# Hard attention: the marks of sixteen units split 5 to 11 between GpSimd and ScalarE, in place of 3 to 5 of eight

### What is the reference?

```python
Q = (x @ WQ.T).reshape(n, HEADS, HEAD_DIM).transpose(1, 0, 2)   # n 2048, HEADS 8, HEAD_DIM 32
K = (x @ WK.T).reshape(n, HEADS, HEAD_DIM).transpose(1, 0, 2)
V = (x @ WV.T).reshape(n, HEADS, HEAD_DIM).transpose(1, 0, 2)
energy = Q @ we.T + be
attn = jnp.einsum('hqd,hkd->hqk', Q, K) * SCALING + energy
attn = attn + jnp.where(adj > 0, 0.0, -jnp.inf)
attn = jax.nn.softmax(attn, axis=-1)
hard = (attn == jnp.max(attn, axis=-1, keepdims=True)).astype(jnp.float32) / HEADS
out = jnp.einsum('hqk,hkd->hqd', hard, V)
```

### Which lines change?

The pattern that says who marks a unit gets a period of sixteen units. POOL marked units 0, 4, 6, 8, 12, 14 of sixteen and now marks 0, 4, 6, 9, 13; ACT marks the rest. The eleven units of ACT are 1, 2, 3, 5, 7, 8, 10, 11, 12, 14, 15. The order of the other work on every engine stays.

```diff
-    ON_ACT, ON_POOL = (1, 2, 3, 5, 7), (0, 4, 6)
+    PERIOD = 2 * H
+    ON_POOL = (0, 4, 6, 9, 13)
+    ON_ACT = tuple(k for k in range(PERIOD) if k not in ON_POOL)
...
-            if k % H in heads:
-                return sem, len(heads) * (2 * i + k // H) + list(heads).index(k % H) + 1
+            if k % PERIOD in heads:
+                return sem, len(heads) * (i + k // PERIOD) + list(heads).index(k % PERIOD) + 1
...
             for n in range(NT * H):
-                if n % H in ON_POOL:
+                if n % PERIOD in ON_POOL:
                     pool.wait_ge(maxed, 2 * n + 2)
...
-                own = n % H in ON_ACT
+                own = n % PERIOD in ON_ACT
...
-                if n >= 1 and (n - 1) % H in ON_ACT:
+                if n >= 1 and (n - 1) % PERIOD in ON_ACT:
                     mark(n - 1)
```

### Where does the old version spend its time?

How to read it: one execution, slowest core, us unless ns; L and a number is a source line. 1 busy time by engine, 2 the same in 40 slices (tenths; PEclk the granted TensorE clock), 3 DMA queues, 4 the chain that set the end, 5 groups by cost and what they waited for, 6 DMA issues and landing times. The chain is left out here.

```text
span 2097.8 us, 35267 instructions
## 1 busy us (share of the span) xinstructions
PE 1814.8 (87%) x14464; PEld 996.3 (47%) x14464; DVE 1025.9 (49%) x1771; ACT 868.4 (41%) x895; POOL 349.3 (17%) x81
## 2 busy tenths in 40 slices
PE   5369997598999999999999999999999477777776
PEld 4249897254444444444444444444444334444444
DVE  5779987736022212222122212221222869999997
ACT  5649984302111321122112211221113357888887
POOL 1000000000000000000000000000000008999996
PEclk9579999699999999999999999999999689999999
DMA  8411110200000000000000000000000050000000
GB/s 305 175 67 43 44 43 2 89 1 4 1 0 1 1 1 1 1 1 1 1 1 1 1 1 1 1 1 1 0 1 1 16 121 4 9 5 5 8 5 8
DMA packets 17264, 50.72 MB, mean 24 GB/s; under 512 B 3689, under 2 KB 11497, under 8 KB 13801
## 3 DMA queue, kind: packets, MB, share of 16 engines
q1 hardware_dynamic: 17136, 48.85, 6.9%
HBM read 36.91 MB, written 5.64 MB: 20 GB/s over the span
## 5 line engine op out<-in xcount | busy, mean ns | idle before, releaser
L900 PE MATMUL psum<-arena 128*128 128x512 fp8e4 x2816 | 615.4, 380 | 9.6 <-DVE arena L1383 7.5
L1276 PE MATMUL psum<-arena 128*128 128x512 f16 x2160 | 487.0, 380 | 0.0
L900 PEld LDWEIGHTS psum<-arena 128*128 128x128 f16 x2816 | 275.4, 98 | 342.3 <-issue 14.7
L1793 DVE CUSTOM_DVE_ANT_0 arena<-psum,arena 128x1024 f32<-128x1024 f32 x256 | 313.3, 1252 | 29.8 <-issue 24.6
L1276 PEld LDWEIGHTS psum<-arena 128*128 128x128 f16 x2160 | 201.5, 98 | 253.7 <-issue 27.2
L1383 DVE SCALAR_TENSOR_TENSOR arena<-psum,arena 128x512 f16<-128x512 f32 x80 | 55.3, 692 | 458.7 <-ACT arena L1473 458.7
L1840 POOL TENSOR_SCALAR arena<-arena 128x2048 uint8<-128x2048 f32 x48 | 260.8, 5441 | 90.0 <-DVE arena L1793 89.7
L403 POOL PARTITION_ALL_REDUCE scales<-scales x5 | 1.8, 358 | 1577.6 <-DVE scales L385 1577.6
L1482 ACT ACTIVATE arena<-psum,arena,scales 128x512 f32<-128x512 f32 x120 | 93.3, 777 | 368.6 <-PE psum L1276 368.6
L1683 PE MATMUL psum<-arena 128*128 128x512 f16 x512 | 155.5, 390 | 94.1 <-DVE arena L1793 89.3
L1473 ACT ACTIVATE arena<-psum 128x512 f16<-128x512 f32 x80 | 47.8, 597 | 386.4 <-PE psum L900 386.4
(11 more groups left out here) (191 smaller groups left out, 1677.9 us busy)
## 6 DMA issues: line engine op xcount, KB each, us to landing
arena<-in_adj_dram SPq DMA_DIRECT2D x16, 1024.0 KB, 6.4
arena<-s_rows_dram SPq DMA_DIRECT2D x8, 1024.0 KB, 4.8
arena<-arena SPq DMA_DIRECT2D x48, 128.0 KB, 2.3
parts_dram<-arena SPq DMA_DIRECT2D x1, 3392.0 KB, 11.5
arena<-parts_dram SPq DMA_DIRECT2D x1, 3392.0 KB, 13.5
arena<-in_L_WgT_dram SPq DMA_DIRECT2D x1, 2304.0 KB, 14.7
arena<-in_x_dram SPq DMA_DIRECT2D x1, 2048.0 KB, 10.4
out_dram<-arena SPq DMA_DIRECT2D x16, 128.0 KB, 1.7
```

What stands on the lines that cost most here:

```text
L900: mm = nc.tensor.matmul(c.psum[:, bank, :], values[:, j, k * P:(k + 1) * P], moving[b // FT][:, j, chunk * CH:(chunk + 1) * CH], start=(j ...
L1276: mm = nc.tensor.matmul(bank, mp[b][:, k, g * P:(g + 1) * P], mov, start=False, stop=(last and n == total))
L1793: nc.vector.tensor_tensor_reduce(scores[:, k % 4, at], c.psum[:, 2 * half:2 * half + 2, :].rearrange("p b n -> p (b n)"), mask[:, (k // H) ...
```

### What were the times without the change?

| | |
|---|---|
| time, median of 3 (lowest to highest) | 2102.03 us (2100.78 to 2102.46) |
| the profiled execution: its time, its span | 2099.71 us, 2097.8 us |
| the units of the last layer | from about 1725 to 2092 us of the span |
| L1793 on DVE, half a unit | x256, mean 1252 ns |
| L1840 on POOL, a mark | x48, mean 5441 ns |
| L1833 on POOL, a clip of the mask | x14, mean 5442 ns |
| L1896 on ACT, a mark | x80, mean 2004 ns |
| L1887 on ACT, a keep | x128, mean 1025 ns |
| PE, of one unit: half of the scores, turn, take | 0.60, 0.61, 0.63 us |
| busy between 1795 and 1840 us: PE, DVE, ACT, POOL | 32.14, 40.93, 37.96, 43.43 of 45 us |

### Did it help?

The kernel now needs 2.2% more time.

The changed kernel takes 2148.27 us (median of five runs; 2146.03 to 2151.66) against 2101.2 us (median of five) of the kernel before, timed beside it on the same chip. The ratio is 1.0225, with a 95% interval of 1.0211 to 1.0239: slower by 47 us. The forecast was 2152 us, with a range of 2134 to 2172. The profiled execution has a span of 2145.9 us, 48.1 us more than before. The diff adds two lines, so that L1793 of before is L1795 here, L1833 is L1835, L1840 is L1842, L1877 is L1879, L1887 is L1889, L1896 is L1898, L1683 is L1685, L1697 is L1699 and L1709 is L1711.

The account below looks back on a forecast made before the run. The prediction took DVE to bound the layer and summed 2102 + 38 (POOL's order at the boundary) + 14 (PE's clock) - 2 (shorter tail) = 2152 us, range 2134 to 2172.

Parts of the forecast that it names:

- the clip and mark of unit 9 delay DVE by 5.5 us in seven iterations, 38 us: At the boundary between an iteration's two tiles, POOL clips before marking unit 9; DVE begins unit 13 5.5 us later: 38 us.
- the clock may fall during the wait: PE idles about 5 us per boundary; a fall to 1.2 GHz adds 2 to 4 us each, up to 28, taken as 14.
- ACT has room for one mark more: ACT gets one more mark of 2.0 us in sixteen units, which fits ACT's window.
- a shorter tail gives back 1 to 2 us: The shorter tail gives back 1 to 2 us, entered as minus 2 in the sum.
- POOL's relief could give about 2090 us: Rival: four score buffers hide the late clip and mark, DVE's 0.86 us per tile could go; faster by over 0.2%: 0.03.

### Why was the prediction right in its main mechanism and its total, and where its terms were off?

The kernel became slower by 47 us because POOL reaches the mark of unit 9 (the comparison of its scores with their maximum) too late. Before, POOL marked unit 8 while ACT still built the next tile's mask; now unit 8 is ACT's and unit 9 is POOL's. POOL works in program order: at the boundary between the two tiles of an iteration of sixteen units the clip, POOL's last step on that mask, stands ahead of unit 9. POOL idled 3.13 us there until ACT had made the mask, clipped for 5.43 us, and began the mark 6.3 us after the unit was ready. PE turns (transposes) the marks of unit 9 before it takes (multiplies with the values) unit 8 and makes the scores of unit 13, so it stood idle for 5.34 us, and DVE, the bound of the layer, got the scores 6.13 us late. With the clip moved behind the mark of unit 9, and nothing else changed, the kernel took 2103.9 us in place of 2148.27 us, and DVE's waits for scores fell from 48.1 to 5.2 us.

PE's order is not the only thing that held DVE. The code also starts unit 13 on DVE only when unit 9 is marked, as the two share one of four score buffers. DVE was free at 1866.77 and unit 9 was marked at 1869.91, so that some 3.1 of the 6.13 us would stand whatever PE's order were. This is read from the code and the trace; no run changed PE's order.

The Trainium skill's page "TensorE: Matmul & The Clock Gate" (section "Architectural detail: the array is 16× 32×32, not 1× 128×128") states that the queues of ACT and DVE are strictly first in, first out, and GpSimd's too, for each of its cores. The trace agrees for POOL: it stood idle at the clip until 1859.06, though unit 9 had been ready since 1858.15.

Point by point:

- **That the clip and mark of unit 9 delay DVE by 5.5 us in seven iterations, 38 us.** Right in mechanism, a little high. Sixteen units took 51.24 us against 44.76 us, so 6.48 us more. With PE kept at work by repeated matmuls, so that its clock stayed full, they took 50.01 us: 1.23 us are the clock, and 5.25 us, or 37 us in seven, compare with the forecast. The difference lies in the part of PE: the forecast let DVE begin about 2.2 us after the mark of unit 9, and with the clock full it began 1.77 us after it, as turn, take and scores overlap a little. With the clip behind unit 9 sixteen units took 45.05 us, so that 0.3 of the 5.25 us are not POOL's order; 4.95 us are, 35 us in seven.
- **That the clock may fall during the wait: 2 to 4 us per boundary at an even chance, 14 us.** The term was mis-sized. PE's wait recurs in all seven iterations (37.4 us in seven waits), and in the one read closely the clock stood at 0.50 after 5 us of idling; but it costs 1.23 us each, 8.6 us in all. With eight repeats of a finished take put into the wait the kernel took 2139.24 us and had the clock at 1.00. The forecast's own price for a fall that is sure would have been 14 to 28 us; halving it for the even chance brought it near by luck. The size was off because only the work between the turn of unit 9 and the first scores of unit 13 lies on DVE's path: turn and take took 1.04 and 1.06 us in place of 0.61 and 0.63 us. What PE did slowly behind them was hidden under DVE's passes and the output of a tile, and after 1876 the clock was full again.
- **That ACT has room for one mark more.** Nearly right. With five marks on POOL, but units 12 and 14 in place of 9 and 13, and eleven on ACT, the kernel took 2102.9 us (ratio 1.0011, 1.0001 to 1.0021). What the forecast put at nothing is 0.3 us per iteration, 2 us in seven. The trace suggests ACT's extra mark: at the boundary ACT does both halves of the mask, keeps (copies of turned marks) and now unit 8's mark in a row, and PE's turn of unit 8 waits 0.31 us for it.
- **That a shorter tail gives back 1 to 2 us.** Wrong, and of the other sign: it costs about 2 us. The forecast named no path for this gain. POOL's last mark does end sooner, 0.6 us ahead of DVE's last maximum in place of 2.9 us behind it. But units 14 and 15 are now both ACT's, and in ACT's order both marks stand ahead of the keep of unit 13. In the timeline of the kernel before, DVE's last maximum is done at 2084.87 and this keep begins 2.03 us later:
```profile
2084.99 2.00 ACT L1896 ACTIVATE arena<-arena 128x2048 uint8<-128x2048 f32 x1 [0.58 <-DVE arena L1793]
...
2086.90 1.00 ACT L1887 ACTIVATE arena<-psum 128x1024 uint16<-128x1024 uint16 x1
```
  In that of the changed kernel it is done at 2131.02, and the keep begins 3.22 us later:
```profile
2130.45 3.88 ACT L1898 ACTIVATE arena<-arena 128x2048 uint8<-128x2048 f32 x2
...
2134.24 1.01 ACT L1889 ACTIVATE arena<-psum 128x1024 uint16<-128x1024 uint16 x1
2135.39 1.01 PE L1699 MATMUL psum<-arena 128*128 128x64 f16 x16 [3.62 <-ACT arena L1889]
```
  PE then idled 3.62 us and ran the rest of the tail slowly, its turn of the last unit but one at 1.04 us where it took 0.65 us. So DVE idles 11.48 us ahead of its last output in the changed kernel, against 9.53 us before:
```profile
2094.49 0.48 DVE L1808 SCALAR_TENSOR_TENSOR arena<-psum,arena 128x256 f32<-128x256 f32 x1 [9.53 <-PE psum L1697]
...
2142.58 0.48 DVE L1810 SCALAR_TENSOR_TENSOR arena<-psum,arena 128x256 f32<-128x256 f32 x1 [11.48 <-PE psum L1699]
```
  The two other splits bear this out. With units 12 and 14 on POOL, so that POOL keeps unit 14, it idles 9.49 us, as before; with only the clip moved, units 14 and 15 both on ACT, it is 11.48 us again:
```profile
2099.70 0.48 DVE L1810 SCALAR_TENSOR_TENSOR arena<-psum,arena 128x256 f32<-128x256 f32 x1 [9.49 <-PE psum L1699]
...
2097.37 0.48 DVE L1810 SCALAR_TENSOR_TENSOR arena<-psum,arena 128x256 f32<-128x256 f32 x1 [11.48 <-PE psum L1699]
```
- **That, were the wait hidden, POOL's relief could give about 2090 us.** Neither half came. DVE would have needed unit 9's mark at 1866.77, 8.6 us after the unit was ready, and POOL needed 11.8 us, so four score buffers did not hide it. And where the wait was taken away, the lighter POOL gained nothing: 2103.9 us with the clip moved and 2102.9 us with units 12 and 14 on POOL, against 2100.06 us before.

In sum the forecast had 38 + 14 - 2 = 50 us. The runs and traces show 34.7 us of POOL's order, 8.6 of clock, 2.0 of the remainder put down to ACT, 2.0 of tail and 0.7 ahead of the layer, 48.0 of the 48.1 us between the two spans. The mechanism was understood; that the total came out so close is in part luck, as terms that were too high met terms that were left out or had the wrong sign.

### What carries over to other kernels?

When work is moved between engines, a lower load says nothing about when each piece comes: list what stands ahead of it in its new engine's order, and what that waits for. Here POOL's busy time fell by 43 us and the kernel lost 47 us, because the mark of unit 9, newly POOL's, came to stand behind a clip whose input is late. A slow step with a late input belongs ahead of a unit that is due late (with unit 12 next behind the clip the kernel took 2102.9 us), or behind the urgent piece (with the clip behind unit 9, 2103.9 us). And a busy engine need not be the bound: POOL was busy 43.43 of 45 us before, and taking work off it made no kernel here faster.

### What did the runs show of the hardware?

In a single wait of 5.3 us of PE its granted clock fell from 1.00 to 0.50, the 1.2 GHz level, and this makes a wait dearer than it is long: 6.13 us on DVE for a delay of 4.90 us. The Trainium skill's page "TensorE: Matmul & The Clock Gate" (section "HAM oscillation — how this bites in real kernels") describes the same for waits on transfers: each pause throttles the clock again, and the next burst starts at the low level. The trace agrees in the boundary read closely, with an engine's late result in place of a transfer. About 4 us of repeated matmuls in the wait, whose results are not needed, held the clock at 1.00 and gave about 9 us of 2148 us back, although PE still idled 1.60 us each time.
